# FFN stages with four activated buffers, three turned buffers, and turns two blocks ahead

**Profiler page.** The page is one execution under the profiler, slowest core; times in us unless marked ns, Lnnn a source line. Parts: engine busy times, 40 slices in busy tenths (PEclk is TensorE's granted clock), DMA queues, the critical chain, the costliest instruction groups (busy, mean ns, idle before and its releaser), DMA issues.

```text
span 3172.3 us, 70265 instructions
## 1 busy us (share of the span) xinstructions
PE 2532.4 (80%) x22942; PEld 1657.5 (52%) x22942; DVE 1775.0 (56%) x5530; ACT 1449.3 (46%) x3050; POOL 1633.0 (51%) x1870
## 2 busy tenths in 40 slices
PE   2329967999999499522499969999999999949991
PEld 1227755777777377422388823333333333328881
DVE  3533336777776243455322268888888888722224
ACT  1114424555555244201255427777777776725450
POOL 5765654676764366466455544345354451225551
PEclk9999988999999699755699969999999999969995
DMA  7122322223222232222222221111111111012225
GB/s 163 47 68 80 88 79 84 82 77 86 85 63 55 75 115 86 85 75 72 65 74 74 67 73 40 49 43 51 45 45 53 38 43 37 15 41 72 73 73 170
DMA packets 264270, 222.57 MB, mean 70 GB/s; under 512 B 66278, under 2 KB 244460, under 8 KB 263404
## 3 DMA queue, kind: packets, MB, share of 16 engines
q1 hardware_dynamic: 229372, 146.98, 17.1%
q0 software_dynamic: 34560, 71.11, 6.7%
HBM read 114.00 MB, written 107.53 MB: 70 GB/s over the span
## 4 chain that ended last, share of the span: by engine, by line
PE 68%; DVE 8%; POOL 7%; issue 6%; DMA 5%; ACT 3%; SPq 2%; ACTq 0%; POOLq 0%; DVEq 0%
PE PS L498 16%; PE PS L589 13%; PE PS L502 9%; PE PS L678 7%; PE PS L647 6%; PE PS L626 5%; POOL slot_inputs L1063 5%; DMA slot_inputs<-xs,slots 2%; PE PS L696 2%; DVE xr L1176 2%; ACT arena L826 2%; PE PS L630 2%; DVE mxs L1382 2%; PE PS L634 2%; PE PS L655 1%
## 5 line engine op out<-in xcount | busy, mean ns | idle before, releaser
L1063 POOL DMA_INDIRECT slot_inputs<-xs,slots x512 | 504.4, 985 | 774.2 <-DVE slots L1247 426.2
L920 ACT ACTIVATE arena<-PS 128x512 f32<-128x512 f32 (+1 forms) x1344 | 698.4, 588 | 283.3 <-PE PS L647 154.0
L1070 POOL DMA_INDIRECT choice_outputs<-arena x568 | 545.4, 960 | 478.1 <-DVE arena L1354 238.5
L1382 DVE TENSOR_REDUCE mxs<-PS 128x1 f32<-128x512 f32 x1024 | 650.2, 682 | 115.6 <-PE PS L626 109.7
L626 PE MATMUL PS<-w,q 96*128 96x512 f16 x1024 | 392.6, 385 | 17.1 <-DVE mxs L1382 13.9
L647 PE MATMUL PS<-q,w 100*128 100x512 f16 x1024 | 387.4, 381 | 15.7 <-ACT arena L920 15.6
L826 ACT ACTIVATE arena<-PS 128x256 f16<-128x256 f32 (+2 forms) x586 | 260.2, 444 | 239.3 <-PE PS L502 188.0
L1339 DVE TENSOR_TENSOR arena<-PS,arena 128x256 f16<-128x256 f32 x284 | 120.3, 424 | 401.6 <-ACT arena L826 392.8
L878 ACT ACTIVATE arena<-PS,b1c 128x256 f32<-128x256 f32 x568 | 222.6, 475 | 252.0 <-PE PS L589 252.0
L1385 DVE TENSOR_REDUCE mxs<-PS 128x2 f32<-128x320 f32 x512 | 246.8, 489 | 156.8 <-PE PS L634 151.0
L589 PE MATMUL PS<-W,arena 128*128 x2272 | 289.8, 281 | 0.4
(11 more groups left out here) (180 smaller groups left out, 3960.6 us busy)
## 6 DMA issues: line engine op xcount, KB each, us to landing
arena<-slot_inputs SPq DMA_DIRECT2D x284, 129.0 KB, 2.1
G<-choice_outputs SPq DMA_DIRECT2D x128, 256.0 KB, 3.4
qk_parts<-qk SPq DMA_DIRECT2D x64, 256.0 KB, 2.1
q<-qk_parts SPq DMA_DIRECT2D x128, 96.0 KB
choice_outputs<-arena POOLq DMA_INDIRECT x568, 2.3
slot_inputs<-xs,slots POOLq DMA_INDIRECT x512, 2.4
qk_parts<-qk SPq DMA_DIRECT2D x64, 128.0 KB, 2.0
W<-qk_parts SPq DMA_DIRECT2D x128, 48.0 KB
```

Source lines behind the costliest of these rows:

```text
L920: activate(pT[:, u % PTR, 0:n], PS[:, SC0 + u % NSC[a], 0:n], ACT.Exp, scale=SCALE).then_inc(s_pe, 1)
L1063: g.indirect_dma_start(Xs, bass.IndirectOffsetOnAxis(ap=slots[:, s, c, k:k + 1], axis=0), xs[:, n % XSR, k], None).then_inc(s_scat[c][n % ...
L1070: g.indirect_dma_start(Yt, bass.IndirectOffsetOnAxis(ap=xid[:, b % XRING, j, D:D + 1], axis=0), yb[:, b % YRING, j], None).then_inc(s_ysc[ ...
L1382: vec.tensor_reduce(mxs[:, m % 2, p % NT, QROWS + col:QROWS + col + 1], PS[:, MX0 + u % NMX], AX, ALU.max)\
```

**Starting point.**

- median of 3 runs: 3173.93 us (3172.82 to 3174.95)
- the profiled execution: 3174.06 us, span 3172.3 us
- TensorE (PE) busy: 2532.4 us (80%)
- VectorE, ScalarE, GpSimd busy: 1775.0, 1449.3, 1633.0 us
- blocks of FFN 0 between 240 and 440 us: one in 3.08 us
- blocks of FFN 3 between 2900 and 3060 us: one in 3.7 us
- granted clock of TensorE in these stretches: 1.00

**Task.**

```python
x = L0_attn_x                                                  # (16, 512, 128)
x = x + 0.5 * _L0_ffn_ref(_layernorm(x), router_w, w1, w3, w2)     # FFN 0
x = x + _L0_attn_ref(_layernorm(x), ...)
x = x + 0.5 * _L0_ffn_ref(_layernorm(x), router_w, w1, w3, w2)     # FFN 1
x = x + 0.5 * _L1_ffn_ref(_layernorm(x), Wg, bg, W1, b1, W2, b2)   # FFN 2
x = x + _L1_attn_ref(_layernorm(x), ...)
x = x + 0.5 * _L1_ffn_ref(_layernorm(x), Wg, bg, W1, b1, W2, b2)   # FFN 3

# _L0_ffn_ref: 8 experts, top 2, hidden width 256
gate = silu(einsum('th,ehf->etf', x, w1)); up = einsum('th,ehf->etf', x, w3)
expert_out = einsum('etf,efh->eth', gate * up, w2)
# _L1_ffn_ref: 8 experts, top 2, hidden width 512
h = gelu(x @ W1[e] + b1[e]); y = h @ W2[e] + b2[e]
```

**Change tried.**

`hact` gets four buffers in place of two and `xbT` three. The turn of a block goes two blocks ahead of its up product in the programs of TensorE, ScalarE and VectorE; before the loop, two blocks are turned. The PSUM buffers (two each for turned rows, up and down products) and the ring of 8 loaded blocks are as they were; the arena in SBUF grows from 8704 to 8976 values per partition.

```diff
+HRING, URING = 4, 2
+TRING = 3
-ARENA = max(XRING * BJ * XC + 2560 + YRING * 256, 8704)
+ARENA = max(XRING * BJ * XC + TRING * BS + HRING * 1024 + YRING * 256, 8704)
...
 TensorE, ffn
-                    if b >= 2:
-                        pe.wait_ge(s_gt if f < 2 else s_act, blk(f, b - 2))
+                    if b >= URING:
+                        pe.wait_ge(s_gt if f < 2 else s_act, blk(f, b - URING))
...
-                expert(0)
-                expert(1)
-                turned(0)
+                for b in range(2):
+                    expert(b)
+                    turned(b)
                 for b in range(NBLK + LAG):
                     if b + 2 < NBLK:
                         expert(b + 2)
-                    if b + 1 < NBLK:
-                        turned(b + 1)
+                        turned(b + 2)
...
 ScalarE, ffn
-                        if b >= 2:
-                            eng.wait_ge(s_gt, blk(f, b - 2))
+                        if b >= HRING:
+                            eng.wait_ge(s_gt, blk(f, b - HRING))
...
-                    if b >= 2:
-                        eng.wait_ge(s_y, blk(f, b - 2))
+                    if b >= HRING:
+                        eng.wait_ge(s_y, blk(f, b - HRING))
...
-                    if b >= 2:
-                        eng.wait_ge(s_u, blk(f, b - 2))
-                    copy(xbT[:, b % 2, 0], PS[:, XB + b % 2, 0:BS]).then_inc(s_xhi, 1)
+                    if b >= TRING:
+                        eng.wait_ge(s_u, blk(f, b - TRING))
+                    copy(xbT[:, b % TRING, 0], x_turned(b)).then_inc(s_xhi, 1)
...
                 turned(0)
+                turned(1)
...
-                    if b + 1 < NBLK:
-                        turned(b + 1)
+                    if b + 2 < NBLK:
+                        turned(b + 2)
...
 VectorE, ffn
-                    if b >= 2:
-                        v.wait_ge(s_y, blk(f, b - 2))
+                    if b >= HRING:
+                        v.wait_ge(s_y, blk(f, b - HRING))
...
                 turned(0)
+                turned(1)
...
-                    if b + 1 < NBLK:
-                        turned(b + 1)
+                    if b + 2 < NBLK:
+                        turned(b + 2)
```

More of the change, by code:

```diff
@@ L177, in build @@
         at = XRING * XW
-        xbT = view(at, 2 * BS, F16).rearrange("p (r i c) -> p r i c", r=2, i=2)
-        hact = view(at + 2 * BS, 2 * 1024).rearrange("p (r c) -> p r c", r=2)
-        yb = view(at + 2 * BS + 2048, YRING * 256).rearrange("p (r j d) -> p r j d", r=YRING, j=BJ)
+        xbT = view(at, TRING * BS, F16).rearrange("p (r i c) -> p r i c", r=TRING, i=2)
+        hact = view(at + TRING * BS, HRING * 1024).rearrange("p (r c) -> p r c", r=HRING)
+        yb = view(at + TRING * BS + HRING * 1024, YRING * 256).rearrange("p (r j d) -> p r j d", r=YRING, j=BJ)
         stage = view(0, 2 * E * F0).rearrange("p (r c) -> p r c", r=2)
@@ L301, in tb, with x_turned, rows_out, upper @@
             return TB2 if a == 0 and p % 2 else TB
+        def x_turned(b):
+            return PS[:, XB + b % 2, 0:BS]
+        def rows_out(b):
+            return PS[:, YB + b % 2, 0:BJ * D]
+        def upper(b):
+            return PS[:, UB + 2 * (b % URING):UB + 2 * (b % URING) + 2].rearrange("p a b -> p (a b)")
         def group(a, s, g):
@@ L566, in turned @@
                     for j in range(BJ):
-                        ins = turn(PS[:, XB + b % 2], xb[:, b % XRING, j, 0:D], P, ident[:], j * P)
+                        ins = turn(x_turned(b), xb[:, b % XRING, j, 0:D], P, ident[:], j * P)
                     ins.then_inc(s_tx, 1)
@@ L571, in up @@
                     pe.wait_ge(s_xev, blk(f, b))
-                    if b >= 2:
-                        pe.wait_ge(s_gt if f < 2 else s_act, blk(f, b - 2))
-                    u = PS[:, UB + 2 * (b % 2):UB + 2 * (b % 2) + 2].rearrange("p a b -> p (a b)")
+                    if b >= URING:
+                        pe.wait_ge(s_gt if f < 2 else s_act, blk(f, b - URING))
+                    u = upper(b)
                     for c in range(2 * C if f < 2 else C):
@@ L577, in up @@
                         ins = product(u[:, c * BS:(c + 1) * BS], lambda i: W[:, i, bass.ds(off[b] + (c % C) * P, P)],
-                                      lambda j: xbT[:, b % 2, j])
+                                      lambda j: xbT[:, b % TRING, j])
                     ins.then_inc(s_u, 1)
@@ L584, in down @@
                         pe.wait_ge(s_yev, blk(f, b - 2))
-                    h = hact[:, b % 2, 2 * BS:4 * BS] if f < 2 else hact[:, b % 2]
+                    h = hact[:, b % HRING, 2 * BS:4 * BS] if f < 2 else hact[:, b % HRING]
                     for j in range(BJ):
@@ L588, in down @@
                             at = c * BS + j * P
-                            ins = mm(PS[:, YB + b % 2, j * D:(j + 1) * D], h[:, at:at + P],
+                            ins = mm(rows_out(b)[:, j * D:(j + 1) * D], h[:, at:at + P],
                                      V[:, bass.ds(off[b] + c * P, P)], start=c == 0, stop=c == C - 1)
@@ L868, in activated @@
                     eng.wait_ge(s_u, blk(f, b))
-                    u = PS[:, UB + 2 * (b % 2):UB + 2 * (b % 2) + 2].rearrange("p a b -> p (a b)")
+                    u = upper(b)
                     if f < 2:
-                        if b >= 2:
-                            eng.wait_ge(s_gt, blk(f, b - 2))
-                        activate(hact[:, b % 2, 0:2 * BS], u[:, 0:2 * BS], ACT.Silu, scale=1 / WS).then_inc(s_act, 1)
+                        if b >= HRING:
+                            eng.wait_ge(s_gt, blk(f, b - HRING))
+                        activate(hact[:, b % HRING, 0:2 * BS], u[:, 0:2 * BS], ACT.Silu, scale=1 / WS).then_inc(s_act, 1)
                         return
-                    if b >= 2:
-                        eng.wait_ge(s_y, blk(f, b - 2))
+                    if b >= HRING:
+                        eng.wait_ge(s_y, blk(f, b - HRING))
                     for c in range(C):
-                        ins = activate(hact[:, b % 2, c * BS:(c + 1) * BS], u[:, c * BS:(c + 1) * BS],
+                        ins = activate(hact[:, b % HRING, c * BS:(c + 1) * BS], u[:, c * BS:(c + 1) * BS],
                                        ACT.Gelu_apprx_tanh, bias=b1c[:, bass.ds(off[b] + c, 1)], scale=1 / WS)
@@ L891, in stored @@
                         eng.wait_ge(s_ysc[(b - YRING) % XRING], block_done(f, b - YRING))
-                    copy(flat(yb[:, b % YRING]), PS[:, YB + b % 2, 0:BS]).then_inc(s_yev, 1)
+                    copy(flat(yb[:, b % YRING]), rows_out(b)).then_inc(s_yev, 1)
                 turned(0)
+                turned(1)
                 if f >= 2:
@@ L1338, in turned @@
                     v.wait_ge(s_xhi, blk(f, b))
-                    vec.tensor_tensor(xbT[:, b % 2, 1], PS[:, XB + b % 2, 0:BS], xbT[:, b % 2, 0], ALU.subtract)\
+                    vec.tensor_tensor(xbT[:, b % TRING, 1], x_turned(b), xbT[:, b % TRING, 0], ALU.subtract)\
                        .then_inc(s_xev, 1)
                 def gated(b):
-                    u = PS[:, UB + 2 * (b % 2) + 1]
+                    u = upper(b)[:, 2 * BS:4 * BS]
                     v.wait_ge(s_act, blk(f, b))
-                    if b >= 2:
-                        v.wait_ge(s_y, blk(f, b - 2))
-                    vec.scalar_tensor_tensor(hact[:, b % 2, 2 * BS:4 * BS], u, 1 / WS, hact[:, b % 2, 0:2 * BS],
+                    if b >= HRING:
+                        v.wait_ge(s_y, blk(f, b - HRING))
+                    vec.scalar_tensor_tensor(hact[:, b % HRING, 2 * BS:4 * BS], u, 1 / WS, hact[:, b % HRING, 0:2 * BS],
                                              ALU.mult, ALU.mult).then_inc(s_gt, 1)
@@ L1353, in stored @@
                         v.wait_ge(s_ysc[(b - YRING) % XRING], block_done(f, b - YRING))
-                    vec.tensor_tensor(yb[:, b % YRING], PS[:, YB + b % 2, 0:BS].rearrange("p (j d) -> p j d", j=BJ),
+                    vec.tensor_tensor(yb[:, b % YRING], rows_out(b).rearrange("p (j d) -> p j d", j=BJ),
                                       bcast(b2b[:, bass.ds(off[b], D)], BJ, 1), ALU.add).then_inc(s_yev, 1)
                 turned(0)
+                turned(1)
                 for b in range(NBLK + LAG + 1):
-                    if b + 1 < NBLK:
-                        turned(b + 1)
+                    if b + 2 < NBLK:
+                        turned(b + 2)
                     if f < 2 and b < NBLK:
```

**Effect.** New time over old: 1.0078, so slower.

The changed kernel takes 3197.64 us (median of 9 runs, 3194.02 to 3206.89) against 3174.49 us for the kernel before (median of 10 runs): ratio 1.0078, 95% interval 1.0068 to 1.0088. It is 23 us slower. The profiled executions have spans of 3197.2 and 3172.3 us, and a mean granted clock of 0.918 and 0.919 of full speed, so the clock isn't the difference.

The account below looks back on a forecast made before the run. The prediction took TensorE to be the limit, with almost no waits to remove. From 3173.9 us it took 1 for earlier turned rows and added 2 for FFN starts and 2 for late loads: 3176 us, range 3167 to 3189.

Parts of the forecast that it names:

- that slack of 0.3 us: FFN 0 and 1: load there at 340.7, formerly turned about 344.1, now at 341.0; late loads cost 0 to 4 us.
- The load that the prediction followed: In FFN 0, the block load issued at 338.6 us, counted as landing 2.1 us later, at 340.7.
- TensorE as the limit: Where the change acts, TensorE limits and hardly waits; an FFN 0 block takes 3.08 us, with the same products afterwards.
- The cost at the start: At each FFN's start the third block's turn precedes the first up product: TensorE loses about 0.45 us, times four: 2 us.
- The ceiling of the gain: FFN 2 and 3: up products waited for turned rows only 2.3 us in the whole kernel, so at most that is gained.
- its strongest way to a faster kernel: FFN 2 and 3: waits met earlier save TensorE's sequencer 0.1 us in 142 blocks, 3160 us; faster by over 0.2%: chance 0.17.
- More slack for loads in FFN 2 and 3: In FFN 2 and 3 VectorE evicts the down product earlier than before, so the loads' slack grows; no size given.
- The sum: Whole kernel: 3173.9, less 1 of the 2.3 us gain, plus 2 for the starts, plus 2 for late loads: 3176 us.

**Why the prediction was wrong.**

The forecast was 3176 us, within 0.2% of before; the kernel took 3197.6 us, 0.8% slower.

- **The main cause, named but sized far too small.** The prediction said that turning a block earlier takes one block from the slack of its load, leaves 0.3 us, and costs 0 to 4 us in FFN 0 and 1 (2 us in its sum). The mechanism was right, the size was not: FFN 0 and 1 took 31.4 us longer. One more buffer for loaded blocks, with all of the change kept, took the kernel from 3197.6 to 3166.7 us, and one buffer less in the kernel before, with none of the change, took it from 3175.5 to 3207.5 us. The loss is the missing load slack.
- **The step that failed** was to judge that slack of 0.3 us by the landings of 13 loads in 40 us (median 2.1 us, longest 2.7 us), and to give the scatters ahead of them no spread at all. A load starts only when the scatter of the block that had its buffer has landed. In FFN 0 of the kernel before, those scatters landed 1.27 us after their instruction as a rule but up to 3.4 us after it, so that 9 of 63 loads were issued more than 3.9 us behind the one ahead, not 3.1; and a load itself took up to 3.7 us. The load that the prediction followed landed 3.3 us before its turn, but 23 of the 63 landed less than one block (3.08 us) before theirs, the worst 1.0 us, and their shortfalls add up to 18 us. After the change TensorE waited 13.2 us in 15 waits in FFN 0, 7.8 us of it (8 waits) behind late scatters and 5.4 us (7 waits) for loads that took 2.6 to 4.0 us themselves, and 21.3 us in 19 waits in FFN 1. The spread was there before the change, hidden by some 3 us of slack.
- **TensorE as the limit: right.** With one more row buffer and all of the change kept, FFN 0 took 211.6 us, before the change 211.8 us: turning earlier neither shortens nor lengthens its blocks where loads have room.
- **The cost at the start: right in kind.** TensorE was to lose 0.45 us per FFN, because the third block's turn now stands in front of the first up product. In FFN 0 the third turn began at 231.81 us as forecast, though the first up product began 0.9 us later than before, not 0.45. From first turn to first down product the four FFNs took 0.4, 0.9, 0.0 and 0.3 us longer, 1.6 us in place of 2.
- **The ceiling of the gain: wrong.** It was put at 2.3 us, the idle time of the up products, since ScalarE and VectorE had slack. FFN 2 and 3 gained 6.5 us, and of that 5.4 us is busy time of the up products (230.7 to 225.3 us), which no idle time shows. It comes with the four activated buffers: with them and the turns one ahead, the kernel took 3166.5 us; with two of them and the turns two ahead, 3206.6 us. With two buffers gelu runs beside an up product, with four beside a down product. That this overlap is what lengthened the up products wasn't isolated. The prediction did name a saving in FFN 2 and 3, as its strongest way to a faster kernel, but put it at 14 us and on TensorE's sequencer.
- **More slack for loads in FFN 2 and 3: wrong, without a cost.** It was to grow there, because VectorE copies the down product out earlier. From a load's landing to its turn there were 5.1 us in FFN 2 before (median) and 2.6 us after. With the deeper rings and the turns one ahead it was 6.3 us, so the rings did add about 1.1 us; turning a block earlier took 3.7 us. What was left, 0.9 us at the least, was enough, and no turn waited for a load there beyond the first blocks.
- **The sum.** Its terms (3173.9 - 1 + 2 + 2) add up to 3176.9 us, not 3176; that changes nothing above.
- **Open:** why scatters and loads land late. In FFN 0 of the kernel before and of the changed one, every scatter that landed over 2.1 us after its instruction and every load that took over 2.5 us fell together with a 16 KB instruction packet, and mostly one part of a scatter was late and the rest on time, which points to a part held up behind the packet. But no run changed the number of 16 KB packets (added instructions on VectorE brought 15 more of 8 KB, and FFN 0 took 224.1 us with and without them), and in FFN 1 four of the 19 waits ended 8 to 15 us after the last such packet.

**What to carry to other kernels.**

When a stage is started one block earlier, count the whole ring that feeds it, from the product that frees a buffer to the landing of the next load, and take each link's longest time over the whole stage, not the median and not a stretch of 40 us: a slack that only the median leaves is lost at every late landing. A look-ahead by one more block needs one more input buffer; here that one buffer is worth 31 us. The deeper rings behind the product alone gave the same time (3166.5 us) as rings, look-ahead and ninth buffer together (3166.7 us), so here they are better taken alone. Judge an engine's slack by what runs beside it as well, since moving gelu off the up products went with 5 us less busy time on TensorE, the limiting engine.

**What the runs showed of the hardware that was not expected.**

- The scatters are issued evenly and land unevenly. In FFN 0 of the kernel before, the last part of a block's scatter landed 1.27 us (median) after the second instruction when no 16 KB instruction packet ran in that time and 2.32 us (up to 3.39) when one did, which is about every fourth block; mostly one part was late. Block loads show the same. That the packet is the cause is argued from this coincidence.
- The instruction queues' packets are part of the DMA traffic: 209 of 16 KB, median 1.1 us each, one per four blocks in FFN 0, and 129 of 8 KB, median 0.45 us.
- 1776 added instructions on VectorE in FFN 0, all waits already met, cost nothing: 211.8 us for FFN 0 with them and 211.6 us without, where loads have room.
